# Moving one 128x128 product behind eight score products in a transformer block on one core

**Profiler page.** The page is one execution under the profiler, slowest core; times in us unless marked ns, Lnnn a source line. Parts: engine busy times, 40 slices in busy tenths (PEclk is TensorE's granted clock), DMA queues, the critical chain, the costliest instruction groups (busy, mean ns, idle before and its releaser), DMA issues.

```text
span 58.0 us, 1432 instructions
## 1 busy us (share of the span) xinstructions
PE 53.3 (92%) x521; PEld 36.7 (63%) x521; DVE 39.9 (69%) x97; ACT 35.1 (61%) x80; POOL 24.2 (42%) x37
## 2 busy tenths in 40 slices
PE   2998899999999999999999999999999999999900
PEld 2976685777767766746673673776478454779700
DVE  3200881999795997969997986995848096678550
ACT  5304629555976993877356276295649769627910
POOL 1950038988888899999820000000002205000500
PEclk9999999999999999999999999999999999999999
DMA  0563540011010100010001001000010110200041
GB/s 0 160 158 45 176 100 0 0 2 2 1 13 1 2 1 1 1 2 11 1 6 2 1 1 2 6 12 1 0 1 1 42 49 11 87 4 0 0 135 46
DMA packets 7758, 1.57 MB, mean 27 GB/s; under 512 B 5704, under 2 KB 7752, under 8 KB 7752
## 3 DMA queue, kind: packets, MB, share of 16 engines
q1 hardware_dynamic: 7288, 1.42, 12.8%
q10 hardware_dynamic: 432, 0.07, 0.7%
q0 software_dynamic: 32, 0.00, 0.0%
HBM read 0.92 MB, written 0.52 MB: 25 GB/s over the span
## 4 chain that ended last, share of the span: by engine, by line
PE 86%; DVE 6%; ACT 2%; issue 2%; DVEq 0%; ACTq 0%
PE S L593 24%; PE OB L632 12%; PE E L620 7%; PE S L547 4%; PE MB L566 3%; PE MA L575 3%; PE MA L661 3%; PE MA L656 3%; PE E L558 3%; PE E L554 3%; PE MA L570 2%; PE MB L651 2%; PE S L620 2%; PE MB L666 1%; PE S L651 1%
## 5 line engine op out<-in xcount | busy, mean ns | idle before, releaser
L409 DVE TENSOR_REDUCE mx<-S 128x2 f32<-128x512 f32 x30 | 19.3, 682 | 6.2 <-PE S L593 4.5
L286 ACT ACTIVATE ex<-E 128x512 f32<-128x512 f32 x26 | 14.1, 595 | 8.8 <-PE E L620 8.6
L593 PE MATMUL S<-kt,qt 16*128 16x256 f32 (+1 forms) x120 | 17.1, 402 | 0.0
L620 PE MATMUL E<-qt,kt 17*128 17x256 f32 (+1 forms) x112 | 17.0, 400 | 0.0
L593 PEld LDWEIGHTS S<-kt,qt 16*128 16x128 f32 (+1 forms) x120 | 10.9, 191 | 5.2 <-DVE mx L409 3.9
L241 POOL TENSOR_TENSOR res<-fr,x1c 128x256 f32<-128x256 f32 x3 | 2.2, 728 | 23.1 <-DVE fr L436 23.1
L620 PEld LDWEIGHTS E<-qt,kt 17*128 17x128 f32 (+1 forms) x112 | 11.1, 184 | 0.1
L225 POOL TENSOR_SCALAR pick<-qidx_f 128x128 f32<-128x128 f32 x16 | 10.3, 645 | 1.2
L632 PE MATMUL OB<-ex,vp 128*32 128x256 f32 x112 | 7.5, 384 | 0.2
L632 PEld LDWEIGHTS OB<-ex,vp 128*32 128x32 f32 x112 | 3.1, 109 | 3.7 <-issue 2.6
L233 POOL TENSOR_TENSOR pick<-pick 128x1024 f32<-128x1024 f32 (+3 forms) x4 | 4.9, 1235 | 0.2
(11 more groups left out here) (137 smaller groups left out, 87.1 us busy)
## 6 DMA issues: line engine op xcount, KB each, us to landing
qt<-mx SPq DMA_DIRECT2D x32, 1.0 KB, 1.9
xs<-in_x_dram SPq DMA_DIRECT2D x3, 128.0 KB, 2.2
out_dram<-res SPq DMA_DIRECT2D x3, 128.0 KB, 1.7
wqkv_n<-in_L_conv_Wqkv_dram SPq DMA_DIRECT2D x1, 192.0 KB, 2.8
out_dram<-res SPq DMA_DIRECT2D x2, 64.0 KB, 1.5
xs<-in_x_dram SPq DMA_DIRECT2D x1, 64.0 KB, 2.0
xs<-in_x_dram ACTq DMA_DIRECT2D x1, 64.0 KB, 2.2
wproj_n<-in_L_conv_Wproj_dram SPq DMA_DIRECT2D x1, 64.0 KB, 1.9
```

Of the source, the lines that this page charges most:

```text
L286: act.activation(ex[:, v % NE, :, :].rearrange("p t q -> p (t q)"), exp_bank(n)[:, :], ACT.Exp, scale=float(D) ** -0.5).then_inc(ex_ok, 1)
L409: dve.tensor_reduce(mx[:, v, :], max_bank(v)[:, :].rearrange("p (t k) -> p t k", t=NT), AX_X, ALU.max, negate=True).then_inc(max_ok, 1)
L593: last = pe.matmul(max_bank(v)[:, t * T:(t + 1) * T], qt[r:r + n, b, gi, t:T:NT], kt[r:r + n, b, gi, :], start=True, stop=True)
L620: last = pe.matmul(exp_bank(at)[:, t * T:(t + 1) * T], kt[r:r + n, b, gi, t * P:(t + 1) * P], qt[r:r + n, b, gi, :], start=True, stop=True)
```

**Starting point.**

- time, median of 2 runs: 60.2 us (60.08 to 60.33)
- profiled execution: its time, its span: 59.82 us, 58.0 us
- PE busy: 53.3 us (92%), 521 matmuls
- PEld busy: 36.7 us (63%)
- DVE, ACT, POOL busy: 39.9 us (69%), 35.1 us (61%), 24.2 us (42%)
- share of PE, DVE, ACT in the chain that ended last: 86%, 6%, 2%
- granted TensorE clock: 1.0

**Computes.**

```python
def reference(x, ...):                       # x: (4, 128, 16, 16), f32
    x = x + _L0_conv_ref(_ln_c(x), gamma, beta, Wqkv, bqkv, Wproj, bproj)
    t = _to_tokens(x)                        # (4, 256, 128)
    t = t + _L0_ffn_ref(_ln_t(t), qidx, scales, W)
    return _from_tokens(t, x)

# _L0_conv_ref: layer norm, Q, K, V = t @ Wqkv.T + bqkv, 8 heads of 16,
#   A = softmax(Q K^T / 4), O = A V, O @ Wproj.T + bproj
# _L0_ffn_ref: w_lora = dequantized 4-bit weights; out = (x @ w_lora.T) @ W.T
```

**Modification.** The call `feed(1)`, one product of a 128x128 weight with 128x256 data into the bank `MB`, stands behind the two rounds of score products of the last four heads in TensorE's program. The programs of the other engines are as before.

```diff
                 for v in range(FIRST_LATE, FIRST_LATE + GH):
                     score_exp(v, t)
             weigh(LATE_G)
-            feed(1)
             for t in range(NT):
                 for v in range(FIRST_LATE + GH, NB):
                     score_exp(v, t)
+            feed(1)
             project_o(LATE_B)
             weigh(LATE_G + 1)
             pe.wait_ge(x1_ok, LATE_B + 1)
```

**Outcome.** New time over old: 1.0063, so slower.

The changed kernel takes 60.87 us (median of 39 runs, 60.05 to 61.86), the kernel before beside it 60.38 us (38 runs, 59.68 to 60.90). The ratio is 1.0063, 95% interval 1.0033 to 1.0094, that is 0.38 us (0.20 to 0.57): a little slower. The runs of either kernel lie in three groups some 0.45 us apart (apart from three of the changed kernel above 61.7), and a ratio takes only those within 1.5% of its kernel's fastest, so it also depends on how many runs fall into each group. Group by group the medians are 59.82, 60.28 and 60.72 us before and 60.12, 60.57 and 60.98 us after: 0.26 to 0.30 us more.

The account below looks back on a forecast made before the run. TensorE was taken to bound the kernel's end, with the changed stretch waiting on four VectorE steps up to ot. feed(1) delays the projection from 48.76 to 49.02, about 0.26 us on 60.2: 60.45 us, range 60.1 to 60.8.

Parts of the forecast that it names:

- Step 1: Scores of the last four heads: the fourth's bank is read until 46.83, so they end near 47.95, not 0.5 us earlier.
- Step 2: Score rounds: three heads can start at about 46.3, but the second round waits in order behind the fourth, near 46.88.
- Step 3: feed(1) before the projection: starts about 47.9, takes 0.70 us; projection ends at 49.02 instead of 48.76, losing about 0.26 us.
- Step 4: Behind the projection's start: TensorE has hardly a gap from 48.06 until 53.9, so what delays the projection delays the end.
- The strongest way to the other side: Bank wait costs less, scores end by 47.5, feed(1) fills idle time before ot: 60.2 us, or 60.1 if tail closes up.

**Why the prediction was right.**

The change was forecast to cost about 0.26 us (60.45 us after 60.2, range 60.1 to 60.8), because the score products could not use the place that the feed-forward product left. It cost 0.38 us by the ratio of the times (1.0063, interval 1.0033 to 1.0094, or 0.20 to 0.57 us), 0.26 to 0.30 us when the runs are compared group by group, and 0.31 us in the traces. On the 60.2 us that the forecast started from, the ratio gives 60.58 us; the plain median, 60.87 us beside 60.38 for the kernel before, lies above the range.

In what follows distances are counted in the traces from the start of the weighing of group 5, the last TensorE step ahead of the change. Behind it come the scores of the last four heads, each in its own PSUM bank, and the projection, which waits for VectorE's attention output `ot`; the "last result" is the last VectorE step of the program.

**The main cause.** The product stood where TensorE had to wait anyway. In front of the scores it was free: with it left out altogether, the projection's result and the last result came at 3.50 and 10.50 us, just as with it. It filled the wait almost exactly: the scores began behind it at 1.56 us, and the bank that the last head needs was read until 1.57. Behind the scores it stands in front of a projection that everything after waits for, and the two came 0.31 us later, at 3.81 and 10.81.

**Step 1, the scores do not end earlier: held.** Two heads began 0.63 us sooner and the third, which waited for its bank too, 0.44, but the last head's bank E1 was read by ScalarE until 1.57 us, the last head started at 1.62, and the scores ended at 2.75 us against 2.74 before. Two runs show that this read is the cause. With the last head's scores in a free bank the scores ended at 2.27, and the projection's result and the last result fell back to 3.50 and 10.50, which is the whole loss in the traces. With E1 read last of four instead of third, the read ended 0.49 us later, and so did everything behind it.

**Step 2, early heads are worth nothing while one is late: held.** The scores ended 1.13 us behind the start of the last of the four heads, whenever that was: it started at 1.62 and they ended at 2.75 in the changed kernel, at 1.62 and 2.75 with the product left out, at 1.14 and 2.27 with the free bank, at 2.11 and 3.24 with E1 read last. In the kernel before, where all four started together at 1.56 to 1.57, the two rounds took 1.18 us. And the second round of the early heads, ready by its banks, began in the changed kernel at 48.50, just behind the fourth head's first weight load at 48.49. The Trainium skill, "TensorE: Matmul & The Clock Gate", section "Part 3: Packing small matmuls — row/col tiling", says that matmuls start and end strictly in program order even where they overlap; this trace agrees, with the 48.50 behind the 48.49.

**Step 3, the product in front of the projection: right in kind, 0.05 us too small.** The scores were put at an end of 2.69 and ended at 2.75; the product was started at 47.9 in the old trace's time and given 0.70 us, which with 0.43 for the projection makes 2.64 + 0.70 + 0.43 = 3.77 (49.02, that is 3.76, in the forecast). Measured from the end of the scores, it adds 0.63 and the projection behind it 0.43: 2.75 + 0.63 + 0.43 = 3.81. In the kernel before, ot released the projection at 2.80 and its fresh start took 0.70: 3.50. The difference is 0.31 instead of 0.26.

**Step 4, no slack behind the projection: held.** In the kernel before, TensorE was busy for 5.84 of the 5.84 us from the projection's start at 48.06 to 53.90. With the product put behind the projection instead, the projection's result came at 3.50 again, and the last result at 10.99, 0.49 later than before. VectorE's scaling of batch 1 was forecast to fit in before the projection's result, and just did: in the changed kernel it ended at 50.71, and the residual sum began at 50.72, 0.04 behind the projection's result as before.

**What fell.** The strongest way to the other side was that the scores would end by 47.5 on the old trace's clock, 2.24 us from the weighing, and the product would fill the idle time before ot. That needs the bank: it is what the kernel with the free bank did (2.27). That ScalarE's earlier exponentials would let the tail close up was not seen either: the last result was later by the same 0.31 as the projection.

**What stays open.** The 0.07 us between 0.38 and 0.31 lies inside the interval. One repeat of the changed kernel gave a ratio of 1.0116 (1.0073 to 1.0158) although its distances in the trace were the same to 0.01 us; and the kernel with the free bank had a ratio of 1.0056 (1.0002 to 1.0111) though its distances were those of before. In all eight traced executions the time is the start of the weighing plus the distance of the last result plus 4.03 to 4.08 us, so there the rest of the difference lies ahead of the changed stretch. For the runs without a trace this is not shown, and why the runs fall into groups stays open.

**What to carry to other kernels.**

Before moving work out of a place, ask what that place waits for: if the work behind it waits for a bank, and the result after that for another engine, the work there is free, and a place behind the last wait is not: here the product cost 0.31 us directly in front of the projection and 0.49 us directly behind it. For products that ran side by side, the release time of the last bank counted, not that of the others. Where a change moves 0.3 us and runs differ by 1 us, measure from an event near the change instead of from the start.

**What was not expected of the hardware.**

The instructions ahead of the weighing of group 5 are the same in the two versions, and yet it began between 45.26 and 48.62 us in the traces. In the first trace of the changed kernel the 3.5 us at a clock of 0.51 explain it: ahead of them its chain of waits was level with that of the kernel before (18.51 and 18.53 us at the same product), behind them it was 1.54 us late (22.71 and 21.17), of 1.61 at the weighing. TensorE had been busy without a gap before (8.50 of 8.50 us from 10 to 18.5). In its second trace the early products took twice as long. Its chain of waits, and below it that of the kernel before:

```profile
10.69 0.85 PE E L558 x2
11.54 0.85 PE E L554 x2
```

```profile
8.21 0.43 PE E L558 x2
8.64 0.43 PE E L554 x2
```

The same two products end at 12.39 instead of 9.07, which is 3.32 of the 3.36 us by which this execution is late at the weighing. The traces of the other kernels are late in the same place: there these products end at 9.19 to 9.87, 0.12 to 0.80 late, and the weighing begins 0.26 to 0.87 late. Products of 0.85 us are what the first trace of the changed kernel shows at the lower clock level; but the clock that the second trace records for 0 to 20 us is 1.00, so the slow products were seen there only by their durations.
